# 192 table rows per piece on 96 partitions, three of eight loads on SyncE, a shorter preparation, and normalisation by halves

### Which function is being tuned?

```python
dst = jnp.minimum((3125 * jax.random.uniform(jax.random.fold_in(_gk, 3), (100000,)) ** 2.0).astype(jnp.int32), 99999)
...
edge_mats = (bond_features @ kernel + bias).reshape(e, d, d)
neighbors = atom_features[pair_indices[:, 1]]
transformed = jnp.einsum('eij,ej->ei', edge_mats, neighbors)
return jax.ops.segment_sum(transformed, pair_indices[:, 0], num_segments=n_atoms)
...
feat = jnp.concatenate([y[src], ex], axis=1)
m = jax.nn.relu(feat @ W1.T + b1)
s = jax.ops.segment_sum(m, dst, num_segments=n_nodes)
...
edge_index_t = jnp.stack([src, dst], axis=1)
x = _layernorm(x + _L0_gnn_ref(x, edge_attr_16, edge_index_t, L0_gnn_kernel, L0_gnn_bias), axis=-1)
x = _layernorm(x + _L1_gnn_ref(x, edge_attr_16, L1_gnn_W1, L1_gnn_b1, L1_gnn_W2, L1_gnn_b2, src, dst), axis=-1)
```

### Which lines change?

In layer 0's message stage a piece loads 192 table rows (two on each of 96 partitions) in place of 256 on 128, so a piece may span 11 nodes (192 // 17) in place of 15 (256 // 17); `near` is broadcast to 96 partitions. The matmuls keep all 128 partitions, with the rest cleared. SyncE issues 3 row loads of each super, ScalarE 5. The memset of `bonds` moves from GpSimd (two memsets in a row) to VectorE (one), which also clears the unused part of `product`. In the preparation the early bonds' load, split and store move to GpSimd, and the loads of `node_iota` and `node_feats` are issued last and waited for in the next stage. Both layer norms work on two halves of the nodes in turn. Two memsets of the hidden stage move from GpSimd to VectorE.

```diff
--- before.py
+++ after.py
...
@@ -46,7 +46,8 @@
...
 CLOSE_CHUNKS = 2
-CLOSE_ROWS = CLOSE_CHUNKS * 128
+CLOSE_PARTS = 96
+CLOSE_ROWS = CLOSE_CHUNKS * CLOSE_PARTS
...
@@ -243,8 +244,8 @@
...
                 sp.dma_start(rows_i[:, 0, :], by_prep(dst_rows)).then_inc(rows_loaded, 16)
+                sp.dma_start(starts[:, :], span_starts.partition_broadcast(PREP)).then_inc(rows_loaded, 16)
                 sp.dma_start(rows_i[:, 1, :], by_prep(src_rows)).then_inc(rows_loaded, 16)
-                sp.dma_start(starts[:, :], span_starts.partition_broadcast(PREP)).then_inc(rows_loaded, 16)
...
@@ -261,27 +262,29 @@
...
                 sp.dma_start(by_prep(row_table[ROWS_SRC, :]), pick_16[:, 1, :]).then_inc(rows_stored, 16)
-                sp.wait_ge(early_split, 2)
-                sp.dma_start(by_segment(bond_parts_dram[0:BOND, 0:EARLY]), early_high[:, :].bitcast(F32)).then_inc(early_stored, 16)
-                sp.dma_start(by_segment(bond_parts_dram[BOND:, 0:EARLY]), early_low[:, :].bitcast(F32)).then_inc(early_stored, 16)
-                sp.dma_start(node_iota[:, :], node_row.partition_broadcast(EDGE_TILE)).then_inc(nodes_loaded, 16)
-                sp.dma_start(node_feats[:, :, :], x_nodes).then_inc(nodes_loaded, 16)
...
                         sp.dma_start(by_prep(half_table[side, half, :]), halves[:, side, half, :]).then_inc(rows_stored, 16)
-                sp.wait_ge(early_stored, 32)
                 sp.wait_ge(rows_stored, 16 * (3 + 2 * HALVES))
-                sp.wait_ge(nodes_loaded, 32)
+                sp.dma_start(node_iota[:, :], node_row.partition_broadcast(EDGE_TILE)).then_inc(nodes_loaded, 16)
+                sp.dma_start(node_feats[:, :, :], x_nodes).then_inc(nodes_loaded, 16)
...
             def _(pool):
+                pool.dma_start(early_whole[:, :], by_segment(bond_rows[:, 0:EARLY])).then_inc(early_loaded, 16)
...
                 last.then_inc(cleared, 1)
+                pool.wait_ge(early_loaded, 16)
+                nc.gpsimd.tensor_copy(early_high[:, :], early_whole[:, :]).then_inc(early_split, 1)
...
                 nc.gpsimd.tensor_tensor(early_low[:, :], early_whole[:, :], early_high[:, :], ALU.subtract).then_inc(early_split, 1)
+                pool.wait_ge(early_split, 2)
+                pool.dma_start(by_segment(bond_parts_dram[0:BOND, 0:EARLY]), early_high[:, :].bitcast(F32)).then_inc(early_stored, 16)
+                pool.dma_start(by_segment(bond_parts_dram[BOND:, 0:EARLY]), early_low[:, :].bitcast(F32)).then_inc(early_stored, 16)
+                pool.wait_ge(early_stored, 32)
...
@@ -300,9 +303,6 @@
...
                 act.dma_start(x_tiles_sb[:, :, :], x_tiles).then_inc(kernel_loaded, 16)
-                act.dma_start(early_whole[:, :], by_segment(bond_rows[:, 0:EARLY])).then_inc(early_loaded, 16)
-                act.wait_ge(early_loaded, 16)
-                nc.scalar.activation(early_high[:, :], early_whole[:, :], ACT.Copy).then_inc(early_split, 1)
...
@@ -728,7 +730,7 @@
...
         product = sb(ctx, name("product"), [128, 2, CLOSE_CHUNKS, SUPER], F32)
-        near = sb(ctx, name("near"), [128, TABLE_SLOTS, SUPER], U8)
+        near = sb(ctx, name("near"), [CLOSE_PARTS, TABLE_SLOTS, SUPER], U8)
...
@@ -764,7 +768,8 @@
             return isinstance(s, int) and s < n
-        SYNC_PIECES, SCALAR_PIECES = range(PIECES // 2), range(PIECES // 2, PIECES)
+        SYNC_SHARE = 3
+        SYNC_PIECES, SCALAR_PIECES = range(SYNC_SHARE), range(SYNC_SHARE, PIECES)
...
@@ -772,7 +777,7 @@
...
             for w, row in zip(pieces, first_rows):
-                engine.dma_start(table_rows[:, slot, w, :, :], edge_table[bass.ds(row, CLOSE_ROWS), :].rearrange("(p c) d -> p c d", c=CLOSE_CHUNKS)
+                engine.dma_start(table_rows[0:CLOSE_PARTS, slot, w, :, :], edge_table[bass.ds(row, CLOSE_ROWS), :].rearrange("(p c) d -> p c d", c=CLOSE_CHUNKS)
...
@@ -783,12 +788,12 @@
...
                 if first_use(s):
-                    sp.wait_ge(ones_set, 2)
+                    sp.wait_ge(ones_set, 1)
...
                 sp.dma_start(bonds[0:SPLIT * BOND, pair, :, :].rearrange("b s e -> b (s e)").bitcast(F32), bond_parts_dram[:, bass.ds(start, 2 * SUPER)]).then_inc(bond_loaded[pair], 16)
-                sp.dma_start(near[:, pair * 2:pair * 2 + 2, :], near_table[0:1, bass.ds(start, 2 * SUPER)].partition_broadcast(128)
+                sp.dma_start(near[:, pair * 2:pair * 2 + 2, :], near_table[0:1, bass.ds(start, 2 * SUPER)].partition_broadcast(CLOSE_PARTS)
...
@@ -800,15 +805,19 @@
...
             fourfold_loop(sp, body, first=EARLY_SUPERS // TABLE_SLOTS)
+            sp.wait_ge(nodes_loaded, 32)
         def vector_close(dve):
+            nc.vector.memset(bonds[:, :, :, :].bitcast(F32), 1.0).then_inc(ones_set, 1)
+            nc.vector.memset(product[CLOSE_PARTS:128, :, :, :], 0.0).then_inc(product_cleared, 1)
+
...
                     by_group = lambda a: a.rearrange("p (k e) -> p k e", e=GROUP)
-                    nc.vector.scalar_tensor_tensor(out=by_group(product[:, slot % 2, c, :]), in0=by_group(near[:, slot, :]), scalar=close_node[:, c:c + 1],
-                                                   in1=spread_ps[:, SUPER_GROUPS * c:SUPER_GROUPS * (c + 1), 0:GROUP],
+                    nc.vector.scalar_tensor_tensor(out=by_group(product[0:CLOSE_PARTS, slot % 2, c, :]), in0=by_group(near[:, slot, :]), scalar=close_node[0:CLOSE_PARTS, c:c + 1],
+                                                   in1=spread_ps[0:CLOSE_PARTS, SUPER_GROUPS * c:SUPER_GROUPS * (c + 1), 0:GROUP],
...
@@ -882,11 +891,14 @@
...
                         before = (slot - 1) % TABLE_SLOTS
+                        if c == 0 and first_use(s - 1):
+                            pe.wait_ge(product_cleared, 1)
+                            pe.wait_ge(table_cleared, 1)
...
                         turn(s - 1, before, c)
-            pe.wait_ge(ones_set, 2)
+            pe.wait_ge(ones_set, 1)
...
@@ -897,10 +909,6 @@
...
         def pool_close(pool):
-            nc.gpsimd.memset(bonds[:, :, :, :].bitcast(F32), 0.0).then_inc(ones_set, 1)
-            pool.wait_ge(ones_set, 1)
-            nc.gpsimd.memset(bonds[SPLIT * BOND:SPLIT * BOND + 1, :, :, :].bitcast(F32), 1.0).then_inc(ones_set, 1)
-
...
@@ -923,7 +931,8 @@
...
             load(0)
-            pool.wait_ge(ones_set, 2)
+            nc.gpsimd.memset(table_rows[CLOSE_PARTS:128, :, :, :, :], 0.0).then_inc(table_cleared, 1)
+            pool.wait_ge(table_cleared, 1)
...
@@ -968,20 +977,21 @@
                 close_or_far(pe, tensor_close, far_tensor)
-    def normalize(dve, step, layer, value, square, stat, root, variance_done, root_done):
+    def normalize(dve, step, part, at, value, square, stat, root, variance_done, root_done):
         v = nc.vector
-        wide = lambda a: a.unsqueeze(2).to_broadcast([128, NODE_TILES, D])
-        step(v.tensor_reduce(stat[:, :], value[:, :, :], AX.X, ALU.add))
-        step(v.tensor_scalar(stat[:, :], stat[:, :], 1.0 / D, None, ALU.mult))
-        step(v.tensor_tensor(value[:, :, :], value[:, :, :], wide(stat[:, :]), ALU.subtract))
-        step(v.tensor_tensor(square[:, :, :], value[:, :, :], value[:, :, :], ALU.mult))
-        step(v.tensor_reduce(stat[:, :], square[:, :, :], AX.X, ALU.add))
-        step(v.tensor_scalar(stat[:, :], stat[:, :], 1.0 / D, EPS, ALU.mult, ALU.add))
+        n = at.stop - at.start
+        wide = lambda a: a.unsqueeze(2).to_broadcast([128, n, D])
+        step(v.tensor_reduce(stat[:, at], value[:, at, :], AX.X, ALU.add))
+        step(v.tensor_scalar(stat[:, at], stat[:, at], 1.0 / D, None, ALU.mult))
+        step(v.tensor_tensor(value[:, at, :], value[:, at, :], wide(stat[:, at]), ALU.subtract))
+        step(v.tensor_tensor(square[:, at, :], value[:, at, :], value[:, at, :], ALU.mult))
+        step(v.tensor_reduce(stat[:, at], square[:, at, :], AX.X, ALU.add))
+        step(v.tensor_scalar(stat[:, at], stat[:, at], 1.0 / D, EPS, ALU.mult, ALU.add))
         v.sem_inc(variance_done, 1)
-        dve.wait_ge(root_done, 1)
-        step(v.reciprocal(root[:, :], root[:, :]))
-        step(v.tensor_tensor(node_feats[:, 0:NODE_TILES, :], value[:, :, :], wide(root[:, :]), ALU.mult))
+        dve.wait_ge(root_done, part + 1)
+        step(v.reciprocal(root[:, at], root[:, at]))
+        step(v.tensor_tensor(node_feats[:, at, :], value[:, at, :], wide(root[:, at]), ALU.mult))
...
@@ -1349,8 +1374,6 @@
...
             def _(pool):
-                nc.gpsimd.memset(bond[:, :, :, :].bitcast(F32), 0.0).then_inc(bond_cleared, 1)
-                nc.gpsimd.memset(hidden[:, :, :], 0.0).then_inc(hidden_cleared, 1)
...
@@ -1380,6 +1403,8 @@
...
                         nc.vector.tensor_scalar(pick[:, pick_slot(h), :], index[:, slot, :], node_id[:, h:h + 1], None, ALU.is_equal).then_inc(pick_ready, 1)
+                nc.vector.memset(bond[:, :, :, :].bitcast(F32), 0.0).then_inc(bond_cleared, 1)
+                nc.vector.memset(hidden[:, :, :], 0.0).then_inc(hidden_cleared, 1)
...
```

(75 more changed lines are left out.)

### What did one profiled run look like?

How to read it: one execution, slowest core, us unless ns; L and a number is a source line. 1 busy time by engine, 2 the same in 40 slices (tenths; PEclk the granted TensorE clock), 3 DMA queues, 4 the chain that set the end, 5 groups by cost and what they waited for, 6 DMA issues and landing times. The chain is left out here.

```text
span 1864.6 us, 39779 instructions
## 1 busy us (share of the span) xinstructions
PE 1605.3 (86%) x11550; PEld 1302.4 (70%) x11551; DVE 1408.6 (76%) x1644; ACT 1092.1 (59%) x1609; POOL 625.9 (34%) x529
## 2 busy tenths in 40 slices
PE   4287778887999999999999689999999999999674
PEld 3144445555999999999999556666666666666564
DVE  4166667777999999999999367777777677776794
ACT  4011111224999999999999246666666566666561
POOL 0233333000000000000000188888888888886000
PEclk9999899998999999999999689999999999999655
DMA  8598998773000000000000144444444444442000
GB/s 236 145 214 205 210 209 207 157 154 66 1 0 0 0 0 0 0 0 0 0 0 0 41 95 92 103 93 93 93 92 99 85 103 93 93 98 63 1 0 10
DMA packets 191477, 146.76 MB, mean 79 GB/s; under 512 B 151177, under 2 KB 174009, under 8 KB 191442
## 3 DMA queue, kind: packets, MB, share of 16 engines
q1 hardware_dynamic: 103210, 97.22, 21.8%
q0 software_dynamic: 26928, 27.77, 7.6%
q10 hardware_dynamic: 61304, 21.35, 5.3%
HBM read 123.66 MB, written 22.09 MB: 78 GB/s over the span
## 5 line engine op out<-in xcount | busy, mean ns | idle before, releaser
L1116 PE MATMUL src_sums_ps<-src_place,src_masked 125*128 125x400 f32 x3200 | 581.9, 344 | 5.7 <-DVE src_place L1077 5.7
L1116 PEld LDWEIGHTS src_sums_ps<-src_place,src_masked 125*128 125x128 f32 x3200 | 581.6, 188 | 6.5 <-DVE src_masked L1070 6.4
L1360 POOL DMA_INDIRECT node_rows_m<-hidden_table,src_id_m x400 | 526.4, 1316 | 122.1 <-issue 114.8
L1381 DVE TENSOR_SCALAR pick_m<-index_m,consts_sb 128x1000 fp32r<-128x1000 int16 x550 | 428.0, 829 | 183.4 <-PE gather_ps_m L1512 171.2
L1512 PE MATMUL gather_ps_m<-pick_m,pair_parts 128*128 128x500 f32 x1300 | 389.2, 415 | 9.0 <-DVE pick_m L1381 9.0
L810 DVE SCALAR_TENSOR_TENSOR product_m<-near_m,consts_sb,spread_ps_m 128x1000 f32<-128x1000 uint8 x200 | 246.7, 1255 | 148.6 <-PE spread_ps_m L854 101.3
L1038 ACT ACTIVATE src_place<-node_iota,src_quarter_col 125x800 fp32r<-125x800 int16 x300 | 287.8, 960 | 52.2 <-PE src_sums_ps L1116 51.5
L1077 DVE TENSOR_SCALAR src_place<-node_iota,src_quarter_col 125x800 fp32r<-125x800 int16 x500 | 298.8, 631 | 10.0 <-PE src_sums_ps L1116 2.7
L1512 PEld LDWEIGHTS gather_ps_m<-pick_m,pair_parts 128*128 128x128 f32 x1300 | 223.9, 190 | 95.6 <-issue 45.4
L1044 ACT ACTIVATE src_place<-src_place 125x800 fp32r<-125x800 f32 x300 | 247.6, 857 | 0.0
L854 PE MATMUL spread_ps_m<-bonds_m,spread_close_sb 128*128 128x500 f32 x400 | 153.0, 467 | 103.7 <-DMA bonds_m<-bond_parts_dram 97.3
(11 more groups left out here) (139 smaller groups left out, 1373.6 us busy)
## 6 DMA issues: line engine op xcount, KB each, us to landing
table_rows_m<-edge_table ACTq DMA_DIRECT2D x400, 32.0 KB, 3.3
table_rows_m<-edge_table SPq DMA_DIRECT2D x400, 32.0 KB, 3.1
bonds_m<-bond_parts_dram SPq DMA_DIRECT2D x50, 250.0 KB, 3.7
near_m<-near_table SPq DMA_DIRECT2D x50, 250.0 KB, 3.9
index_m<-row_table SPq DMA_DIRECT2D x50, 250.0 KB
bond_m<-bond_parts_dram SPq DMA_DIRECT2D x100, 125.0 KB
bond_m<-bond_parts_dram SPq DMA_DIRECT2D x200, 62.5 KB
mask_m<-half_table SPq DMA_DIRECT2D x100, 125.0 KB, 3.1
```

Source lines behind the costliest of these rows:

```text
L1116: last = nc.tensor.matmul(sums_ps[:, a, b, 0:HALF_QUARTER], masked[:, slot, t, 2 * a:2 * a + 2, :].rearrange("p q c -> p (q c)"), place[:, ...
L1360: pool.indirect_dma_start(node_rows[:, slot, t, :], None, hidden_table, bass.IndirectOffsetOnAxis(src_id[:, at:at + 1], 0)).then_inc(rows_ ...
L1381: nc.vector.tensor_scalar(pick[:, pick_slot(h), :], index[:, slot, :], node_id[:, h:h + 1], None, ALU.is_equal).then_inc(pick_ready, 1)
```

### How fast was the old version?

| | us |
|---|---|
| measured time, median of 3 | 1866.18 (1863.56 to 1867.92) |
| the profiled execution | 1866.22 |
| its span | 1864.6 |
| PE, DVE, ACT, POOL busy | 1605.3, 1408.6, 1092.1, 625.9 |

### What was expected?

The prediction took DMA engines, then SyncE's issuing, to bound the message stage, with ScalarE the new limit. Savings of 38 + 9 + 5.5 + 4 + 2 = 58 us gave 1808 us, range 1784 to 1836.

### Did it help?

New time over old: 1.0335, so slower.

The changed kernel takes 1928.2 us (median of 4 runs, 1922.67 to 1932.93) against 1865.2 us before: a ratio of 1.0335, 95% interval 1.03 to 1.037. It is 63 us slower where 57 us less was forecast. The profiled execution took 1925.03 us, with a span of 1923.4 us. One of the four runs of a kernel further down (five loaded, four used) took 2283.97 us at a granted clock of 0.65 in place of 0.93 to 0.94, and is left out of its time.

The account below looks back on a forecast made before the run.

Parts of the forecast that it names:

- ScalarE as the new limit, at 3.2 us a super: Message stage: five issues at 2.3 us, two copies and register loads make ScalarE the limit, against VectorE's 2.5 us.
- ScalarE's issuing at over 3.7 us a super under load: Message stage: a milder way to a slower kernel; no size or own chance given, slower as a whole 0.04.
- The first two thirds of the stage wait on the DMA engines: Message stage before the change: DMA share 0.95 bounds the first two thirds; a quarter fewer row and near bytes eases it.
- The saving of 38 us in the message stage: Layer 0's message stage: it should shrink by 0.4 us for each of 100 supers, about 38 us.
- SyncE's relief by two issues a pair of supers: Message stage's last third: SyncE's issuing sets about 3.4 us a super; two of eight issues fewer save about 1.1 us.
- Preparation and start, 9 us: Around the message stage: no wait for node loads, one bonds memset for two; node loads share queues, so 9 us saved.
- The layer norms, 5.5 and 4 us, and the hidden stage's start, 2: Closing layer norm's steps halved and partly hidden under matmuls, 5.5 us; first layer norm about 4, hidden stage's start 2.
- A piece of more than 11 nodes, and with it the far path: Message stage: such a piece sends the whole layer down the far path, 100 x 4.1 us more, about 2220 us; chance 0.03.

Follow-up runs that it names:

- five loaded, four used: Changed kernel with row loads split 4 and 4, but ScalarE loads five row numbers at once from the fourth on and uses the last four: 1887.1 us.

### Why was the prediction wrong?

The kernel was forecast at 1808 us, 57 us faster, and took 1928.2, 63 us slower. The main cause is ScalarE's instruction queue in layer 0's message stage. The change gave SyncE three and ScalarE five of the eight row loads of a super, in place of four each; so ScalarE had a fifth row load to issue, and a load of five row numbers into registers that takes 1.13 us in place of 0.31 for four. With the split alone put back to 4 and 4, the changed kernel took 1836.8 us, 91.4 us less.

- **ScalarE as the new limit, at 3.2 us a super.** The engine was the right one, its price was not. The estimate added 0.45 us for a fifth issue to a cycle whose register load stayed at what four numbers cost, and it had no term for the part of the stage in which GpSimd stores. A super took 3.95 us in the two supers read from the changed kernel's profile and 3.96 on average once GpSimd's stores had ended, but 4.99 over supers 10 to 43, under these stores; the stage took 444.1 us in place of 362.5. The two parts were told apart: with four issues each and ScalarE loading five numbers but using four, the kernel took 1887.1 us, 50.3 over the 1836.8 of the 4 and 4 split. With the 3 and 5 split kept and its five numbers loaded as one and four, it took 1877.2; with these same loads and four issues 1838.2, so the fifth issue costs 39 us. Together 50.3 + 39.0 = 89.3 us, against the 91.4 of the split.
- **ScalarE's issuing at over 3.7 us a super under load.** The prediction named this as a milder way to a slower kernel and gave it neither a price nor a chance of its own (slower as a whole had 0.04). It is what happened.
- **Why five numbers cost 1.13 us.** They start at the fourth of eight, so not at a multiple of four. Loads made alone on an idle SyncE took 468 ns for four numbers from a multiple of four and 688 for five; 1035 for four from the next number on, and 1235 for five from the fourth. They fit a reading by which each number is then an access of its own, at about 200 ns. By these loads the fifth number adds 688 - 468 = 220 ns and the start 1235 - 688 = 547. No run had an aligned load of five in the message stage itself. The 4 and 4 split had by its shape only aligned fours. The Trainium skill, in "Runtime: NRT & Kernel Launch", section "Instruction fetch mechanics", puts the load of registers at about 200 ns for each, even in bulk. The runs, whose loads come from SBUF, agree where the load isn't aligned (1235 - 1035 = 200 ns for one more number) and differ where it is: four take 468 ns together, and the measurement decides.
- **The first two thirds of the stage wait on the DMA engines.** This step failed on its own. A busy share of 0.95 was taken for the limit. The waits of SyncE in the kernel before, over 80 to 440 us, read:

```profile
SPq L799 <- PE send_ps_m L863: 1.1, 2, 0.7
SPq L789 <- DVE product_m L810: 0.2, 1, 0.2
```

  1.3 us in 360: SyncE was issuing or loading registers nearly all the time, in both parts of the stage, and its order of work set when the next bonds were asked for. One row issue after another starts every 0.517 us with 128 partitions and every 0.500 with 96, so a quarter less to move gives 0.13 us per two supers and eight issues, an estimate of about 7 us in the stage. Measured, the stage took 354.9 us with 96 partitions and 362.5 before, and 362.1 with 128 partitions put back in an otherwise equal kernel (1847.6 against 1836.8 us in all). The DMA share in the window of 200 to 250 us fell from 0.95 to 0.83 with the pace almost unchanged (3.75 and 3.68 us a super over supers 10 to 55). What made the first part slower than the last is in SyncE's own instructions: in the kernel before, its register load took 0.56 us on average and its four row issues 1.44 over supers 12 to 53, against 0.30 and 1.33 over supers 82 to 97. Why they take longer there is open.
- **The saving of 38 us in the message stage.** It rested on both steps: ScalarE's price and the limit of the DMA engines. With the 4 and 4 split it was 7.6 us; with the split of the change it was a loss of 81.6. Its own working is also a little off, as 0.4 us over 100 supers is 40 and not 38.
- **SyncE's relief by two issues a pair of supers.** It came, 1.0 us a pair, and its two loads of three numbers (0.67 in place of 0.30 us) took 0.7 of it back. It bought nothing: SyncE waited 97 us over 80 to 440 us of the changed kernel for TensorE and VectorE, which waited for ScalarE. Relieving the bounding queue helps only as far as the next queue is below it.
- **Preparation and start, 9 us.** Right in size: the first bond matmul came 10.0 us earlier. The load of bonds that it waits for was issued 15.3 us earlier (61.53 in place of 76.82), but the matmul came 9.0 us behind it in place of 3.7. The prediction had taken something off because the node loads now share the queues; whether they or other loads delay it was not tested.
- **The layer norms, 5.5 and 4 us, and the hidden stage's start, 2.** Right for the layer norms: 5.6 us at the end, where a step of 0.99 us became 0.59 and 0.56 and the first half ran under the second half's matmuls, and 4.1 from the message stage's last copy to the hidden stage's first gather. The 2 us of the hidden stage are not shown: it took 2.6 us less, but in the seven kernels with the change's form of this stage it took between 648.4 and 657.4 us.
- **A piece of more than 11 nodes, and with it the far path.** It did not happen: the profile after shows the same 400 bond matmuls and 800 row loads.

### What carries over to other kernels?

Count an engine's register loads as work of its queue, and look at their address: four row numbers or addresses that start at a multiple of four cost less than half of four that start between (468 against 1035 ns alone). Before work moves from one issuing engine to another, add up the receiving queue's whole cycle (copies, register loads, issues) from the trace and compare it with the cycle that bounds now; here ScalarE was idle for about 0.65 us a super in the later part of the stage before the change and was given 1.3 us more. And a DMA share of 0.95 isn't a limit by itself: ask whether the queue that issues ever waits.

### What did the runs show of the hardware?

- A register load from SBUF costs about 250 ns and 200 more for each access; four 4-byte numbers from a multiple of four are one access (468 ns), unaligned ones are four (1035 ns). Behind other work in the message stage the same loads show 310 ns for four, 672 for three and 1129 for five from the fourth.
- While GpSimd splits and stores the bond features, register loads take longer: ScalarE's loads of five had a mean of 1.77 us then and 1.16 after, those of four before the change 0.55 and 0.32. The cause was not looked into; the longest was 4.27 us, in the kernel that loaded five and used four.
- Issuing a row load of 96 descriptors of 256 bytes takes 317 ns on SyncE and of 128 takes 333; with the register work between them the issues start 500 and 517 ns apart. Between these two sizes the count of issues weighs far more than the size: one issue less saves 500 ns, a quarter less in each saves 17.
